# A new front, experts in pairs, and the first batch's context turned two slots later, in an 8-core attention and mixture-of-experts kernel

## The chip, the cores and the metric

The kernel runs on 8 cores of one Trainium2 chip. Each core handles two of the 16 batches, and no core talks to another. The metric is device time in microseconds (us) of the slowest core. TensorE is the matmul engine (PE in the profile; PEld is its weight load), VectorE is DVE, ScalarE is ACT, GpSimd is POOL, and SyncE (SP) issues most of the transfers.

## The reference

```python
# per batch: x is 512 x 128; 16 heads of 8; LoRA rank 8; 8 experts of 256, top 2
n = layernorm(x)
Q, K, V = (n @ W.T + b + n @ A.T @ B.T / 8 for each of q, k, v)
s = Q K^T / sqrt(8) + slope[h] * (pos_k - pos_q)
ctx = softmax(s) @ V
x1 = x + n + rezero * lora_linear(ctx, Wo, bo, Ao, Bo)
m = layernorm(x1)
w = top-2 of softmax(m @ gate_w + gate_b), the other six set to 0
out = x1 + sum_e w[e] * (relu(m @ w1[e] + b1[e]) @ w2[e] + b2[e])
```

## The kernel before

The order of every engine's work is written out by hand, with semaphores between the engines.

**Front.** SP loads x of the first batch (x_in[0]), the LoRA factors and the weights. DVE takes mean and variance of each token, makes the inverse deviation with a bit-trick seed and three Newton steps (token_scales, lines 970 to 979), and normalises (line 997). PE meanwhile runs matmuls on a constant tile, the warmers (keep_warm, line 712; WARM_FIRST 12 of them, then WARM_NORM 8, WARM_TURN 3, WARM_WHOLE 2), and the LoRA products. It then transposes the normalised tokens (xn0, line 537), and project_first computes the first head group's Q and K in three parts: each part is a product with stack_w (line 614) and a K=1 product that adds the slopes (line 615). ACT and DVE turn each part into the three-way split Kst and Qst (lines 850 and 1120). project_whole(m) computes the Q or K of all heads of a batch; ACT splits it (split_hi, lines 857 and 858), POOL takes the remainder (split_lo, line 442), and SP places the pieces of each later head group with transfers (place_group).

**Attention.** A head group has 4 heads. 8 groups (4 of each batch) times 4 query tiles make 32 steps. The loop has 40 slots of two sides. In slot t PE first computes scores of step t with the queries on the partitions, two heads a side (score, line 646), and DVE takes their row maxima (take_max, line 1008), two instructions a slot, 64 in all. After a group's four steps the maxima are transposed (max0 to max7, line 573), negated by ACT, and SP sends them into rows of Qst. Six slots later (LAG) step w = t - 6 is computed again with the keys on the partitions (score_t, line 661) into a ring of three PSUM banks (4, 5 and 7), ACT takes exp (line 880), and weigh (line 682) multiplies with V and accumulates in the context bank (6). weigh runs by unit: unit 2w + side - 3 is one half (256 queries) of a step, four heads side by side, 8 instructions. After each pair of groups ACT copies the context bank out (copy_ctx, line 895), and the first unit of the next pair, units 16, 32 and 48, waits for that copy.

**Small passes.** small_in_slot(t) lists short PE passes by slot. Those of the first batch's end were ctx0_0 and ctx0_1 in slots 25 and 26 (transposing the context; DVE divides by the sum in scale_ctx, lines 1015 and 1016, ahead of the maxima of slots 26 and 27), attn0 in slot 27, out0 in slot 29 (output projection; DVE adds it in add_out, line 1022, ahead of the maxima of slot 30), x2_0 in slot 35 and gate0 in slot 36. They share the ring banks with the score_t tiles up to slot 31. From step 26 the tiles go to DRAIN_BANKS (4, 5, 2, 3), each bank's first use waiting for the last ring tile in it. After the last maxima DVE normalises the result for the experts (slot 32).

**Experts.** hidden(n) is 6 matmuls of 512 columns (lines 705 to 707), ACT applies relu (line 952), expert_out(n) is 16 instructions (line 810) and DVE adds it (line 1084). The order was hidden(n), expert_out(n - 2), for n from 2 to 17, with small passes of the second batch between.

Of the kernel before, what the change touches and what calls it, by code (L numbers as in the profile page):

```python
# [23 lines left out]
ALU = mybir.AluOpType  # L24
# [16 lines left out]
J = 4  # L41
# [9 lines left out]
NEWTON = 3  # L51

# [26 lines left out]
WARM_FIRST, WARM_NORM, WARM_TURN, WARM_WHOLE, WARM_B = 12, 8, 3, 2, 4  # L79
# [23 lines left out]
SMALL_AFTER_HIDDEN = {2: "ctx1_0", 7: "gate1"}  # L103
SMALL_AFTER_OUT = {2: "ctx1_1", 3: "attn1", 4: "out1", 5: "wT0", 6: "x2_1", 7: "b2_0", 10: "wT1", 12: "b2_1"}
# [61 lines left out]
def layer(nc, d, out):  # L166
    with ExitStack() as ctx:
# [30 lines left out]
        first_exp = sb("first_exp", [P, 1])  # L198
        warmer = sb("warmer", [P, S], BF16)
        x_in = [sb(f"x_in{b}", [P, QT, C]) for b in range(B)]  # L200
# [50 lines left out]
        weights_in = sem("weights_in")  # L251
        x_loaded = [sem(f"x{b}_loaded") for b in range(B)]
# [3 lines left out]
        warmer_set = sem("warmer_set")  # L256
# [96 lines left out]
        def _(sp):  # L353
            sp.dma_start(x_in[0][:, :, :], d["x"][0].rearrange("(q p) c -> p q c", p=P)).then_inc(x_loaded[0], 16)
# [43 lines left out]
        def _(pool):  # L398
# [46 lines left out]
            def scales_of_x1():  # L445

                var, y, a, c = (nr[:, i, QT:] for i in range(4))
                pool.wait_ge(x1_seed, NEWTON + 1)
                link = Chain(pool, x1_newton)
                link(pool.tensor_tensor(a, y, y, ALU.mult))  # L450
                link(pool.tensor_tensor(a, a, var, ALU.mult))
                link(pool.tensor_scalar(a, a, -0.5, 1.5, ALU.mult, ALU.add))
                link(pool.tensor_tensor(y, y, a, ALU.mult))
                link(pool.tensor_tensor(c, mv[:, QT:, 0], y, ALU.mult))
                link(pool.tensor_scalar(shift[:, :], c, -1.0, None, ALU.mult))
# [51 lines left out]
        def _(pe):  # L507
# [99 lines left out]

            def project_first(part):
# [5 lines left out]
                pe.matmul(bank, stack_w[:, qk, :], xnT[0][:, cols], start=True, stop=False)  # L614
                pe.matmul(bank, slope_r[:, qk * C:(qk + 1) * C], slope_r[:, 2 * C + cols.start:2 * C + cols.stop], start=False, stop=True)\
                  .then_inc(projected, 1)
# [68 lines left out]

            def hidden(n):
# [66 lines left out]
            for t in range(SLOTS):  # L753
# [4 lines left out]
                for side in range(2):  # L758
# [55 lines left out]
            for n in range(Y_LAG, EXPERTS + Y_LAG):  # L814
                if n < EXPERTS:
                    hidden(n)
                if n in SMALL_AFTER_HIDDEN:
                    pass_small(SMALL_AFTER_HIDDEN[n])
                expert_out(n - Y_LAG)
                if n in SMALL_AFTER_OUT:  # L820
                    pass_small(SMALL_AFTER_OUT[n])
# [3 lines left out]
        def _(act):  # L825
            act.dma_start(ident[:, :], d["ident"]).then_inc(ident_in, 16)
# [3 lines left out]
            act.activation(first_exp[:, :], ident[:, 0:1], ACT.Exp)  # L830
# [52 lines left out]
            def normalise_x1():  # L883
                act.wait_ge(x1_newton, 6)
# [19 lines left out]
            split_hi(0)  # L904

            for t in range(SLOTS):
                w = t - LAG
                b_step = 0 <= w < STEPS
                if t == 28:
                    copy_small("attn0", attnT)  # L910
# [23 lines left out]
                if t == 38:  # L934
                    exp_logits(0)

            act.wait_ge(b_in, 16 * 2)
            for n in range(Y_LAG, EXPERTS):
# [4 lines left out]
                if n == 7:  # L943
                    copy_small("x2_1", xnT[1][:, :])
                if n == 11:
                    copy_weights_turned(1)
# [6 lines left out]
                if n == 7:  # L953
                    exp_logits(1)
# [3 lines left out]
        def _(dve):  # L958
            link = Chain(dve, dve_step)
            dve.memset(warmer[:, :], 1.0).then_inc(warmer_set, 1)  # L960

# [19 lines left out]
            def seed_x1():  # L981
# [7 lines left out]
                for step in range(NEWTON - 1):  # L989
# [107 lines left out]
            dve.wait_ge(x_loaded[0], 16)  # L1097
            token_scales(x_in[0])
# [29 lines left out]
            for t in range(SLOTS):  # L1128
                if t in (26, 27):
                    scale_ctx(0, t - 26)  # L1130
                if t == 30:
                    add_out(0)
# [4 lines left out]
                if t == 32:  # L1137
                    link(dve.memset(beats[:, :, :, :], 0.0))
                    token_scales(X1[0])
                    normalise(X1[0], xn[0], 0)  # L1140
# [6 lines left out]
                if t == 38:  # L1147
                    gate_weights(0)

            for n in range(Y_LAG, EXPERTS + Y_LAG):  # L1150
                if n == 2:
                    scale_ctx(1, 0)
                if n == 7:
                    split_x(1)
                    gate_logits(1)
                if n == 8:
                    add_b2(0, n - Y_LAG - 1)
                    gate_weights(1)
                if n == 13:
# [86 lines left out]
```

## Time and profile before

| | us |
|---|---|
| median of 3 runs | 177.06 |
| lowest and highest | 173.09, 177.22 |
| the profiled execution | 174.66 |
| its slowest core's span, core 4 | 172.8 |
| the other seven spans | 170.8 to 171.4 |

The profile's page shows one execution on its slowest core. The span runs from the first to the last instruction; 1.86 us of the execution's time lie outside it. In the rows below the first number is the start in us from the span's start, the second the length. "x8" counts instructions that were merged.

### The profile page before, as it was taken

Reading aid. Unit: us, or ns where it says so; the run is one execution under the profiler, and the core shown is the slowest. Engines: PE = TensorE matmul, PEld = TensorE weight load, DVE = VectorE, ACT = ScalarE, POOL = GpSimd, SP = SyncE. Lnnn points to the kernel's source line nnn. Section 1 sums busy time; section 2 is a strip of 40 time slices with the busy share of each in tenths; the row PEclk is TensorE's granted clock in tenths of the full one; section 3 lists DMA queues with packets and bytes.
Section 4 is the critical chain, followed back from the end, with each engine's and each line's share of the span. In section 5 each row is a group of like instructions: output and inputs, shape, how many; then the busy total and the mean of one; then the engine's idle time right before and its main releaser. Section 6 shows DMA issues by size and latency. Waiting matters only on the chain.

```text
span 172.8 us, 3407 instructions; the slowest of 8 cores (170.8 to 172.8 us)
## 1 busy us (share of the span) xinstructions
PE 165.2 (96%) x1290; PEld 97.0 (56%) x1290; DVE 126.8 (73%) x286; ACT 106.9 (62%) x206; POOL 33.0 (19%) x47
## 2 busy tenths in 40 slices
PE   6989989999998999899998999999999999999993
PEld 2534545343343343334453335569999978997892
DVE  1796999899998999989899823287278695224434
ACT  3116745899999999997969997323633533633320
POOL 8703528972100951010000100000000000000000
PEclk9999999999999999999999999699999999999999
DMA  3640231503434231401020000000000000100002
GB/s 98 137 113 2 75 97 40 190 4 96 124 87 131 64 92 45 114 13 55 0 72 0 6 4 0 0 0 6 0 0 0 4 0 0 61 0 4 0 0 63
DMA packets 9651, 7.75 MB, mean 45 GB/s; under 512 B 1793, under 2 KB 8129, under 8 KB 9570
## 3 DMA queue, kind: packets, MB, share of 16 engines
q1 hardware_dynamic: 9152, 6.54, 14.1%
q0 software_dynamic: 192, 0.92, 1.6%
q8 instruction: 10, 0.16, 0.4%
q10 hardware_dynamic: 290, 0.07, 0.3%
q14 instruction: 7, 0.06, 0.1%
HBM read 4.12 MB, written 0.52 MB: 27 GB/s over the span
## 4 chain that ended last, share of the span: by engine, by line
PE 79%; DVE 13%; ACT 2%; DMA 2%; issue 1%; DVEq 0%
PE PS L682 18%; PE PS L661 16%; PE PS L810 16%; DVE rowmax L1008 9%; PE PS L705 5%; PE PS L706 5%; PE PS L707 4%; DMA x_in<-in_x 2%; PE PS L542 2%; PE PS L712 2%; PE PS L646 2%; ACT probs L880 2%; PE PS L537 2%; PE PS L614 1%; PE PS L635 1%; PE PS L601 1%
## 5 line engine op out<-in xcount | busy, mean ns | idle before, releaser
L1008 DVE TENSOR_REDUCE rowmax<-PS 128x2 f32<-128x1024 f32 x64 | 73.8, 1217 | 3.8 <-PE PS L646 3.6
L880 ACT ACTIVATE probs<-PS 128x512 f32<-128x512 f32 x128 | 67.5, 596 | 7.5 <-PE PS L661 6.2
L682 PE MATMUL PS<-probs,V 128*32 128x256 f32 x512 | 41.1, 394 | 1.7 <-ACT full L895 1.7
L661 PE MATMUL PS<-Qst,Kst 32*128 32x512 f32 x128 | 37.0, 495 | 0.2 <-DVE full L1016 0.2
L952 ACT ACTIVATE probs<-PS,b 128x512 f32<-128x512 f32 x28 | 19.2, 687 | 21.9 <-PE PS L707 21.5
L646 PE MATMUL PS<-Kst,Qst 32*128 32x512 f32 x128 | 31.9, 493 | 0.0
L1084 DVE SCALAR_TENSOR_TENSOR x_in<-PS,weight,x_in 128x128 f32<-128x128 f32 x56 | 15.8, 344 | 19.2 <-PE PS L810 19.0
L661 PEld LDWEIGHTS PS<-Qst,Kst 32*128 32x128 f32 x128 | 16.2, 181 | 23.9 <-issue 13.3
L810 PEld LDWEIGHTS PS<-w,probs 128*128 128x128 f32 x224 | 26.8, 192 | 1.0
L810 PE MATMUL PS<-w,probs 128*128 128x128 f32 x224 | 27.0, 275 | 0.0
L682 PEld LDWEIGHTS PS<-probs,V 128*32 128x32 f32 x512 | 10.3, 108 | 17.8 <-ACT probs L880 13.4
L705 PE MATMUL PS<-whole_hi,w_hi 128*128 128x512 f32 x32 | 14.6, 456 | 0.0
L646 PEld LDWEIGHTS PS<-Kst,Qst 32*128 32x128 f32 x128 | 12.0, 181 | 3.5 <-DVE rowmax L1008 1.4
L481 POOL TENSOR_TENSOR nm_lo<-nm_whole,nm_hi 16x128 fp32r<-16x128 f32 x8 | 3.6, 446 | 53.5 <-ACT nm_hi L871 53.5
L706 PE MATMUL PS<-whole_lo,w_hi 128*128 128x512 f32 x32 | 13.1, 410 | 0.0
L712 PE MATMUL PS<-warmer 128*128 128x512 bf16 x37 | 11.7, 452 | 1.4 <-DVE warmer L960 1.4
L707 PE MATMUL PS<-whole_hi,w_lo 128*128 128x512 f32 x32 | 13.0, 406 | 0.0
L705 PEld LDWEIGHTS PS<-whole_hi,w_hi 128*128 128x128 f32 x32 | 6.3, 196 | 3.9 <-issue 2.7
L712 PEld LDWEIGHTS PS<-warmer 128*128 128x128 bf16 x37 | 3.7, 113 | 7.0 <-issue 4.3
L707 PEld LDWEIGHTS PS<-whole_hi,w_lo 128*128 128x128 f32 x32 | 6.3, 196 | 1.5
L706 PEld LDWEIGHTS PS<-whole_lo,w_hi 128*128 128x128 f32 x32 | 6.4, 200 | 0.8
L837 ACT ACTIVATE xnT<-PS 128x512 f32<-128x512 f32 x4 | 2.4, 597 | 6.8 <-PE PS L537 6.7
(108 smaller groups left out, 144.1 us busy)
## 6 DMA issues: line engine op xcount, KB each, us to landing
w<-in_w SPq DMA_DIRECT2D x2, 512.0 KB, 4.9
w<-in_w SPq DMA_DIRECT2D x4, 256.0 KB, 3.0
Kst<-whole_hi SPq DMA_DIRECT2D x14, 64.0 KB, 2.1
Qst<-whole_hi SPq DMA_DIRECT2D x14, 64.0 KB, 2.1
x_in<-in_x SPq DMA_DIRECT2D x2, 256.0 KB, 5.1
Kst<-whole_lo SPq DMA_DIRECT2D x7, 64.0 KB, 2.1
Qst<-whole_lo SPq DMA_DIRECT2D x7, 64.0 KB, 2.1
WT<-in_WT SPq DMA_DIRECT2D x1, 256.0 KB, 5.4
```

What stands on the lines that cost most here:

```text
L646: pe.matmul(PS[:, j, :], Qst[b][rows, g, q * P:(q + 1) * P], Kst[b][rows, g, :], start=True, stop=True)\
L661: pe.matmul(st_bank(J * w + i), Kst[b][rows, g, q * P:(q + 1) * P], Qst[b][rows, g, :], start=True, stop=True).then_inc(st_ready, 1)
L682: last = pe.matmul(ctx_bank[32 * j:32 * j + 32, queries], values[:, at:at + 32], probs[:, w % PROBS_RING, j, queries], start=first, stop=l ...
L705: pe.matmul(bank, w1_hi[:, e, cols], x_hi[b], start=True, stop=False)
L706: pe.matmul(bank, w1_hi[:, e, cols], x_lo[b], start=False, stop=False)
L707: pe.matmul(bank, w1_lo[:, e, cols], x_hi[b], start=False, stop=True).then_inc(hidden_ready, 1)
L712: pe.matmul(PS[:, bank, :], warmer[:, 0:P], warmer[:, :], start=True, stop=True)
L810: last = pe.matmul(bank[:, q * C:(q + 1) * C], h(FC * n + c)[:, q * P:(q + 1) * P], w2[:, FC * e + c, :], start=c == 0, stop=c == FC - 1)
L880: act.activation(probs[:, w % PROBS_RING, B_HEADS[i], :], st_bank(n), ACT.Exp)\
L952: act.activation(h(m), hidden_bank(m), ACT.Relu, bias=chunk_bias(m)).then_inc(h_ready, 1)
L1008: dve.reduce_max(rowmax[k % 2][:, 2 * p:2 * p + 2, q], PS[:, 2 * p:2 * p + 2, :], AX_X).then_inc(max_taken, 1)
L1084: last = dve.scalar_tensor_tensor(out=acc[b][:, q, :], in0=PS[:, bank, q * C:(q + 1) * C], scalar=weight[b][:, q, e:e + 1], in1=before[:, ...
```

## The change

- x_in[0] comes in two halves, one from SP's queue and one from ACT's, the latter ahead of ident.
- The first batch's inverse deviation is now a Sqrt on ACT, a reciprocal on DVE and one Newton step. ACT loads the Sqrt table first and the Exp table after.
- The second batch's early scales: one Newton step on DVE (was two), two on POOL (was one).
- Fewer warmers in the front, two new ones ahead of max0; the slope products come ahead of the products with xnT; project_whole(0) is done in halves, the second behind the first scores; project_whole(1) and V each one side later.
- weigh_whole does a step in one go (512 queries) for the first step of a pair of groups and for steps 25 to 31.
- ctx0_0, ctx0_1, attn0, out0 go from slots 25, 26, 27, 29 to 27, 28, 30, 32; add_out(0) behind the last maxima; gate_weights(0) ahead of early_relu(1).
- Experts in pairs: hidden(n), hidden(n+1), expert_out(n-2), expert_out(n-1); gate1, b2_0, wT1 and b2_1 moved to fit.

```diff
-WARM_FIRST, WARM_NORM, WARM_TURN, WARM_WHOLE, WARM_B = 12, 8, 3, 2, 4
+WARM_FIRST, WARM_NORM, WARM_TURN, WARM_MAX, WARM_B = 8, 5, 1, 2, 4
...
-    names = {-1: ["xn0"], 1: ["v0"], 2: ["xn1"], 5: ["v1"], 25: ["ctx0_0"], 26: ["ctx0_1"], 27: ["attn0"],
-             29: ["out0"], 35: ["x2_0"], 36: ["gate0"]}.get(t, [])
+    names = {-1: ["xn0"], 1: ["v0"], 2: ["xn1"], 5: ["v1"], 27: ["ctx0_0"], 28: ["ctx0_1"], 30: ["attn0"],
+             32: ["out0"], 35: ["x2_0"], 36: ["gate0"]}.get(t, [])
...
-SMALL_AFTER_HIDDEN = {2: "ctx1_0", 7: "gate1"}
-SMALL_AFTER_OUT = {2: "ctx1_1", 3: "attn1", 4: "out1", 5: "wT0", 6: "x2_1", 7: "b2_0", 10: "wT1", 12: "b2_1"}
+SMALL_AFTER_HIDDEN = {2: "ctx1_0"}
+SMALL_AFTER_OUT = {2: "ctx1_1", 3: "attn1", 4: "out1", 5: "wT0", 6: "x2_1", 7: "gate1", 8: "b2_0", 11: "wT1", 13: "b2_1"}
...
-V_FROM_SIDE = (2, 10)
+V_FROM_SIDE = (3, 10)
 XN1_SIDE = 5
-WHOLE_FROM_SIDE = {1: 0, 2: 6, 3: 8}
-WARM_SIDES = {4: 2, 12: 2, 13: 2, 14: 2}
+WHOLE_FROM_SIDE = {0: -1, 1: 1, 2: 6, 3: 8}
+WARM_SIDES = {4: 1, 5: 2, 12: 2, 13: 2, 14: 2}
...
+            def weigh_whole(w):
...
+                for j in range(J):
+                    at = 32 * head(g, j) - 16 * (g % 2)
+                    last = pe.matmul(ctx_bank[32 * j:32 * j + 32, :], values[:, at:at + 32], probs[:, w % PROBS_RING, j, :],
+                                     start=first, stop=q == QT - 1 and g % 2 == 1)
+                last.then_inc(probs_used, 2)
...
             keep_warm(WARM_NORM)
             pass_small("xn0")
+            pe.wait_ge(slope_ready, 1)
+            slopes_first(0)
+            slopes_first(1)
             keep_warm(WARM_TURN)
             pe.wait_ge(weights_ready, 3)
-            pe.wait_ge(slope_ready, 1)
 
             pe.wait_ge(small_emptied, small_before("xn0") + 1)
-            for part in range(len(FIRST_PARTS)):
-                project_first(part)
-            project_whole(0)
-            keep_warm(WARM_WHOLE)
+            project_first(0)
+            project_first(1)
+            slopes_first(2)
+            project_first(2)
+            project_whole(0, 0)
...
-                    if 0 <= unit < 2 * STEPS:
+                    if t > STEPS or (t == STEPS and side == 1):
+                        if side == 1 and w <= STEPS:
+                            weigh_whole(w - 1)
+                    elif unit >= 4 * QT and unit % (4 * QT) < 2:
+
+                        if unit % 2:
+                            weigh_whole(unit // 2)
+                    elif unit >= 0:
                         weigh(unit // 2, unit % 2)
+                    if t == QT and side == 0:
+                        keep_warm(WARM_MAX, CTX_BANK)
...
-            act.activation(first_exp[:, :], ident[:, 0:1], ACT.Exp)
+            act.activation(first_exp[:, 1:2], ident[:, 0:1], ACT.Sqrt)
+            act.wait_ge(eps_set, 1)
+            act.wait_ge(moments_taken, 1)
+            act.activation(deviation[:, :], mv[:, 0:QT, 1], ACT.Sqrt, bias=eps[:, 0:1]).then_inc(deviation_ready, 1)
+            act.activation(first_exp[:, 0:1], ident[:, 0:1], ACT.Exp)
...
-            split_hi(0)
...
+                dve.wait_ge(deviation_ready, 1)
+                link(dve.reciprocal(y, deviation[:, :]))
+                link(dve.tensor_tensor(a, y, y, ALU.mult))
+                link(dve.scalar_tensor_tensor(out=c, in0=a, scalar=-0.5, in1=var, op0=ALU.mult, op1=ALU.mult))
+                link(dve.scalar_tensor_tensor(out=y, in0=c, scalar=1.5, in1=y, op0=ALU.add, op1=ALU.mult))
```

## Rows read from the trace of the kernel before

**Rows 1.** The page, part 1: busy time and share of each engine
```profile
PE 165.2 (96%) x1290; PEld 97.0 (56%) x1290; DVE 126.8 (73%) x286; ACT 106.9 (62%) x206; POOL 33.0 (19%) x47
```
**Rows 2.** Spans and granted TensorE clock by core
```profile
core 0: 171.3 us, clock 0.999
core 4: 172.8 us, clock 0.990
```
**Rows 3.** PE by stretch: length, busy (instructions), granted clock, DMA; core 0, then core 4
```profile
110.00:112.00 2.00, 2.00 (x15) 1.00 0.00 0
110.00:112.00 2.00, 2.00 (x6) 0.56 0.00 0
```
**Rows 4.** Timeline of the front, all engines, 0 to 17 us
```profile
2.23 1.28 ACT L830 ACT_TABLE_LOAD   x1 [2.23 <-issue]
...
4.94 0.87 DVE L965 BATCH_NORM_STATS2 stats<-x_in 128x6 f32<-128x128 f32 x4 [3.55 <-DMA x_in<-in_x]
...
5.27 0.84 ACT L833 ACTIVATE slope_r<-slope_in 1x768 fp32r<-1x768 f32 x1 [1.22 <-DMA slope_in<-in_slopes]
...
8.47 1.11 DVE L997 TENSOR_SCALAR xn<-x_in,mv,nr 128x128 f32<-128x128 f32 x4
...
9.73 0.63 PE L537 MATMUL PS<-ident,xn 128*128 128x128 f32 x4 [0.39 <-DVE xn L997]
...
11.13 1.10 PE L614 MATMUL PS<-xnT,stack_w 128*128 128x512 f32 x2
...
14.16 0.38 PE L615 MATMUL PS<-slope_r 1*128 1x256 f32 x1
...
15.96 0.50 PE L646 MATMUL PS<-Kst,Qst 32*128 32x512 f32 x2
```
**Rows 5.** Timeline of DVE through the attention
```profile
16.52 10.27 DVE L1008 TENSOR_REDUCE rowmax<-PS 128x2 f32<-128x1024 f32 x9 [0.86 <-PE PS L646]
...
31.14 5.76 DVE L1008 TENSOR_REDUCE rowmax<-PS 128x2 f32<-128x1024 f32 x5 [0.65 <-PE PS L646]
37.10 17.24 DVE L1008 TENSOR_REDUCE rowmax<-PS 128x2 f32<-128x1024 f32 x15 [0.20 <-PE PS L646]
54.54 1.23 DVE L1008 TENSOR_REDUCE rowmax<-PS 128x2 f32<-128x1024 f32 x1 [0.20 <-PE PS L646]
56.18 17.23 DVE L1008 TENSOR_REDUCE rowmax<-PS 128x2 f32<-128x1024 f32 x15 [0.41 <-PE PS L646]
...
79.37 2.35 DVE L1008 TENSOR_REDUCE rowmax<-PS 128x2 f32<-128x1024 f32 x2
...
82.35 2.35 DVE L1008 TENSOR_REDUCE rowmax<-PS 128x2 f32<-128x1024 f32 x2
...
90.20 0.69 DVE L1022 TENSOR_TENSOR X<-PS,X 128x512 f32<-128x512 f32 x1 [0.29 <-PE PS L542]
```
**Rows 6.** Timeline of PE at a change of group pair
```profile
53.34 0.64 PE L682 MATMUL PS<-probs,V 128*32 128x256 f32 x8 [0.57 <-ACT full L895]
```
**Rows 7.** Timeline of ACT after the last maxima
```profile
96.93 7.05 ACT L880 ACTIVATE probs<-PS 128x512 f32<-128x512 f32 x14
```
**Rows 8.** Timeline of SP's queue: the last piece of group 2, then the first maxima
```profile
24.53 0.59 SPq L346 DMA_DIRECT2D Qst<-whole_lo  x1
...
26.56 0.63 SPq L377 DMA_DIRECT2D Qst<-nm_hi  x1
...
27.23 0.55 SPq L377 DMA_DIRECT2D Qst<-nm_lo  x1
```
**Rows 9.** Chain of work of core 0: start, length, what
```profile
112.72 1.00 PE PS L682 x16
```
**Rows 10.** Chain of work of core 4 in the experts
```profile
150.57 1.78 PE PS L810 x16
152.35 0.23 PE PS L705
...
153.75 1.78 PE PS L810 x16
```

More of the change, by code:

```diff
@@ L51 @@
 NEWTON = 3
+X1_STEPS_BY_DVE = 1
+X1_LINKS = 4 * (NEWTON - X1_STEPS_BY_DVE) + 2
 PARTS = 3
@@ L197, in layer @@
         rezero = sb("rezero", [P, 1])
-        first_exp = sb("first_exp", [P, 1])
+        first_exp = sb("first_exp", [P, 2])
         warmer = sb("warmer", [P, S], BF16)
+        eps = sb("eps", [P, 1])
+        deviation = sb("deviation", [P, QT])
         x_in = [sb(f"x_in{b}", [P, QT, C]) for b in range(B)]
@@ L447, in scales_of_x1 @@
                 var, y, a, c = (nr[:, i, QT:] for i in range(4))
-                pool.wait_ge(x1_seed, NEWTON + 1)
+                pool.wait_ge(x1_seed, X1_STEPS_BY_DVE + 2)
                 link = Chain(pool, x1_newton)
[L450 to L453, printed above, removed]
+                for _ in range(NEWTON - X1_STEPS_BY_DVE):
+                    link(pool.tensor_tensor(a, y, y, ALU.mult))
+                    link(pool.tensor_tensor(a, a, var, ALU.mult))
+                    link(pool.tensor_scalar(a, a, -0.5, 1.5, ALU.mult, ALU.add))
+                    link(pool.tensor_tensor(y, y, a, ALU.mult))
                 link(pool.tensor_tensor(c, mv[:, QT:, 0], y, ALU.mult))
@@ L606, in pass_small, with slopes_first @@
                 filled(last)
+            def slopes_first(part):
+                n, cols = FIRST_PARTS[part]
+                qk = 1 - n
+                pe.matmul(PS[:, FIRST_BANKS[part], cols], slope_r[:, qk * C:(qk + 1) * C],
+                          slope_r[:, 2 * C + cols.start:2 * C + cols.stop], start=True, stop=False)
             def project_first(part):
@@ L613, in project_first @@
                 bank = PS[:, FIRST_BANKS[part], cols]
-                pe.matmul(bank, stack_w[:, qk, :], xnT[0][:, cols], start=True, stop=False)
-                pe.matmul(bank, slope_r[:, qk * C:(qk + 1) * C], slope_r[:, 2 * C + cols.start:2 * C + cols.stop], start=False, stop=True)\
-                  .then_inc(projected, 1)
+                pe.matmul(bank, stack_w[:, qk, :], xnT[0][:, cols], start=False, stop=True).then_inc(projected, 1)
             def project_whole(m, half=None):
@@ L684, in weigh @@
                 last.then_inc(probs_used, 1)
+            def weigh_whole(w):
+                b, g, q = slot_of_step(w)
+                pe.wait_ge(probs_ready, J * (w + 1))
+                first = q == 0 and g % 2 == 0
+                if w % BSTEPS == 0:
+                    pe.wait_ge(v_placed, b + 1)
+                if first:
+                    pe.wait_ge(ctx_copied, w // (2 * QT))
+                values = V32[b][:, q, :, :].rearrange("p h n -> p (h n)")
+                for j in range(J):
[3 more added lines that the diff above has]
+                last.then_inc(probs_used, 2)
             def hidden(n):
@@ L812, in expert_out @@
                 last.then_inc(y_ready, 1)
[L814 to L821, printed above, removed]
+            for n in range(Y_LAG, EXPERTS + Y_LAG, 2):
+                for k in (n, n + 1):
+                    if k < EXPERTS:
+                        hidden(k)
+                        if k in SMALL_AFTER_HIDDEN:
+                            pass_small(SMALL_AFTER_HIDDEN[k])
+                for k in (n, n + 1):
+                    expert_out(k - Y_LAG)
+                    if k in SMALL_AFTER_OUT:
+                        pass_small(SMALL_AFTER_OUT[k])
         @block.scalar
         def _(act):
+            act.dma_start(x_in[0][:, QT // 2:, :], d["x"][0].rearrange("(q p) c -> p q c", p=P)[:, QT // 2:, :]).then_inc(x_loaded[0], 16)
             act.dma_start(ident[:, :], d["ident"]).then_inc(ident_in, 16)
@@ L988, in seed_x1 @@
                 a, c = (nr[:, i, QT:] for i in (2, 3))
-                for step in range(NEWTON - 1):
+                for step in range(X1_STEPS_BY_DVE):
                     link(dve.tensor_tensor(a, y, y, ALU.mult))
@@ L1095, in add_b2, with scales_of_x0 @@
                 dve.wait_ge(small_emptied, small_before(f"b2_{b}") + 1)
-            dve.wait_ge(x_loaded[0], 16)
-            token_scales(x_in[0])
+            def scales_of_x0():
+                for q in range(QT):
+                    dve.wait_ge(x_first_in if q < QT // 2 else x_loaded[0], 16)
+                    last = dve.bn_stats(stats[:, q, :], x_in[0][:, q, :])
+                link(last)
+                for q in range(QT):
+                    last = dve.bn_aggr(mv[:, q, :], stats[:, q:q + 1, :])
+                last.then_inc(moments_taken, 1)
+                dve.wait_ge(moments_taken, 1)
+                var, y, a, c = (nr[:, i, 0:QT] for i in range(4))
+                dve.tensor_scalar(var, mv[:, 0:QT, 1], EPS, None, ALU.add)
+                dve.wait_ge(deviation_ready, 1)
[3 more added lines that the diff above has]
+                link(dve.scalar_tensor_tensor(out=y, in0=c, scalar=1.5, in1=y, op0=ALU.add, op1=ALU.mult))
+            scales_of_x0()
             normalise(x_in[0], xn[0], 0)
@@ L1128, in _ @@
             for t in range(SLOTS):
[L1129 to L1132, printed above, removed]
+                if t in (28, 29):
+                    scale_ctx(0, t - 28)
                 if t < STEPS:
@@ L1137, in _ @@
                 if t == 32:
+                    add_out(0)
                     link(dve.memset(beats[:, :, :, :], 0.0))
```

26 lines of the change are left out of this document (15 added, 11 removed).

## The prediction

> **What bounds the kernel now.** I read the page first. PE is busy 96% of the span [rows 1], but that share mixes stages with different limits, so the chain of waits and the timelines decide. The spans come next: core 4 is 1.5 us longer than core 0 [rows 2], and the stretch table says where. From 110 to 112 us core 4 runs at a granted clock of 0.56 and core 0 at 1.00 [rows 3], so core 4 spends part of its drain at the lower of TensorE's two levels, 1.2 instead of 2.4 GHz, with PE busy in both. That 1.5 us is one core's.
>
> The span has four stages. In the front (0 to 16.5 us) a serial chain runs: x lands (4.94), statistics, scales (to 8.47), normalising (to 9.58), transposing, projections, first scores at 15.96, first maximum at 16.52 [rows 4]. In the attention until 95.5 us DVE sets the pace. Its maxima come 15 in 17.24 us without a gap [rows 5]; with the last one's 1.22 taken off that is 1.144 us each, 2.29 a slot, while PE needs only about 2.0 a slot. What delays DVE there delays everything; what delays PE does so only once its 0.29 a slot is used up. After the last maximum PE and ACT are level: 14 exps in 7.05 us [rows 7] are 0.50 each, 2.0 a slot. The experts, from the end of the last weigh (113.72 on core 0 [rows 9]), are PE back to back.
>
> **Front: removed 2.8 us.** The sum is made on core 4.
> - Landing of x. Two halves of 128 KB on two queues in place of 256 KB. The trace has no split input. It gains between 0 and 0.8 us (the landing counted from the first issue takes over 4 us, mostly not size, with PE, LoRA and weight loads in the same queues); I take 0.3: statistics start at 4.64.
> - Statistics as before: 4.94 to 6.23 is 1.29, so they end at 5.93. Before, eleven dependent operations follow until 8.47, at 0.2 each: 2.2 us. Now one hop to ACT and a Sqrt on 4 columns (0.3, as short ACT instructions take 0.2 and a hop about 0.1), the reciprocal and three operations (0.8): 1.1. Normalising starts at 7.0 and ends at 8.15, against 9.58. Gain so far 1.4.
> - PE. The transposes run 8.3 to 8.9. Before, three warmers followed (0.65) and the product with stack_w began at 11.13, 1.55 after normalising. Now two slope products (0.43 and 0.31) and one warmer (0.21) follow: 8.9 + 0.95 gives 9.85, 1.7 after normalising. That gives back 0.15. The four fewer first warmers change nothing on core 4, whose transposes waited 0.39 for DVE [rows 4].
> - From there to the first maximum it was 16.52 - 11.13 = 5.4. Now PE does 1.10, 0.63, 0.31, 0.63 and one half of project_whole (0.63), 3.3 in all, then scores 0.57: 3.9. One slope product of each early part, half of project_whole and two warmers are out of the way. DVE must have built two parts by then: its work for the second batch is one Newton step shorter (0.6) and ends about 9.4 + 2.3 = 11.7, two builds 1.25: 12.95, before PE gets to the scores at 13.15.
> - First maximum at 13.75 against 16.52: -2.8. Bounds -3.5 (x lands 0.8 early, 0.2 less of waits) and -1.8 (x lands no earlier, ACT is late with slope_r).
>
> At one place a rule weighs against this. The table load of ACT took 1.28 us and on that core first_exp followed as soon as ident was in [rows 4], so I price the second load at 1.28: Sqrt done at 6.2, Exp table 7.5, its dummy 7.7, slope_r (0.84) 8.55, ahead of the slope products at 8.9. The Trainium skill, page "ScalarE: Activation LUTs", section "What ACT_TABLE_LOAD costs", puts 1.38 us of drain beside each 1.28 us load. By that page slope_r would be ready at 9.9 and the first maximum 1.0 later.
>
> **Sides 0 to 13: 0.6 us back.** Half of project_whole(0) now follows the first scores, so ACT's first split starts about 1.5 us later relative to the first scores, the second 1.2 to 1.9 later. SP's queue carries the pieces of groups 1 and 2 ahead of the first maxima: before, group 2's last piece was issued at 24.53 and the maxima's at 27.23 [rows 8], so some 2 us of slack are spent. PE's side 5 now holds xn1 (waiting for V's copy, which is a side later) and two warmers, and max0 has two warmers before it, 0.4 us. DVE already lost 0.87 before the thirteenth maximum at 31.14 (0.65 of it in one wait [rows 5]); I count its idle at 1.5. So +0.6, between 0.2 and 1.5.
>
> **Weigh whole: 0.5 us gained.** At a change of pair PE sat 0.57 us for the copy [rows 6] and DVE then idled 0.20 and 0.41 [rows 5], twice within DVE's part. With the first half left out nothing waits; but the whole step (512 columns: 0.57 doubled less the 0.14 that does not scale, 1.0 us) then stands ahead of the maxima's transpose, and DVE's second wait stays near 0.4. I take 0.26 for each of the two. Bounds: 0 and 0.61 each.
>
> **Context two slots later, out0 behind the maxima: 0.** Count from the end of slot 27's maxima. Before, that was 84.7 (two maxima begun at 82.35), and the last weigh ended 29.0 later (113.72 [rows 9]). Now two scale_ctx of 0.7 each (79.37 and two maxima make 81.66, the next began at 82.35 [rows 5]), which lay before that point, lie behind it, and add_out with its wait (0.69 and 0.29 [rows 5]) is gone from between the maxima: the last maximum ends 10.7 later. PE then meets a new wait. With one tile fewer in the ring its order shifts by one: step 26's first two tiles go to banks 4 and 5, last used by tiles 2 and 3 of step 25 (before, tiles 1 and 2). ACT has attn0 and the context copy (0.5 each) ahead of these, so score_t(26, 1) starts at 10.9. Then, added up: its pair 11.4, weigh_whole(24) 12.4, max7 12.6, pair 13.0, weigh_whole(25) 14.0, out0 (8 instructions, 1.0) 15.0; slots 33 to 35 at ACT's 2.0 each 21.1; x2_0 0.6; slot 36 with gate0 (1.0) 24.5; slot 37 1.9; two hidden 3.0; weigh_whole(31) 1.0: 30.4. Less the 1.4 of scale_ctx that moved, 29.0: no gain. DVE must finish add_out (0.7) and the 5.15 us of normalising by 21.1, starting at 15.1: it does with 0.1 to spare; its cover gone, each slip is paid in full. Bounds -1.2 (no bank wait) and +1.0.
>
> **Experts in pairs: 0.1 us lost.** One cycle of hidden and expert_out is 3.18 us (150.57 to 153.75), and 16 instructions (1.78) with 6 at 0.23 leave nothing for the change between them [rows 10]. So pairs save nothing that I can see. x2_1 and gate1 moved: DVE must add expert 4, then split x, before hidden(8), about level with PE: +0.1, bounds -0.6 and +0.5.
>
> **Sum.** -2.8 + 0.6 - 0.5 + 0 + 0.1 = -2.6 against the profiled execution's 174.66: 172.1. Of core 4's 1.5 us at the lower clock I count half as gone, since seven of eight cores did not have it: 171.3. The profiled execution lies 2.4 below the median of the runs shown and 1.6 above the lowest.
>
> **Rivals.**
> - *The changes add up to more.* The pair stalls vanish wholly (0.7 more), the bank wait does not arise (1.2) or x lands 0.5 earlier. For it: the same timeline shows slack of PE in every slot. Against: ring order and ACT's load. 169.5, over 2% faster.
> - *The transfers give the front back.* SP's pieces of group 1 or the first maxima come late for slots 4 and 6. For it: slack of 2 us spent. Against: the queue was idle from 25.1 to 26.56 [rows 8]. Another 1.2: 172.7.
> - *The second table load holds the slopes.* Price 1.0 as above: 172.3, within 2%.
> - *The clock falls (the other side).* Fewer warmers, and an idle PE of 1.1 us in slot 32. Core 4's fall came in just this stage. If PE runs the front's projections and the first sides at 1.2 GHz, 3.3 us of products take 6.6 and a side of 1.15 takes 2.3, over DVE's 1.144: five sides make 5.5 more, about 9 in all: 180.8. It decides over 2% slower from some three such sides on. Against: in the front warmers and products leave no gap over 1 us.
>
> **How the numbers follow.** Chances: the forecast 0.45, more gain 0.25, transfers 0.13, table 0.08, clock 0.09. The measurement can tell about 2%, 3.5 us. The forecast's -3.4 sits at that edge, so its own range of 169.8 to 173 is split: 0.22 of its 0.45 counts as faster. Faster 0.47, same 0.46 (the rest, transfers, table and 0.02 of the clock's), slower 0.07. The range 168.0 to 175.0 takes in the bounds of the unknown costs (-4.5 and -0.5 of the sum) and leaves out the clock case and the ends of the first rival.
>
> **What would show it.** Right: first maximum at 13.4 to 14.1; a second table load of 1.28 ending before 8; PE waiting about 1 us for ACT ahead of score_t(26, 1); expert cycle pairs of 6.37. Wrong: a first maximum after 15; DVE idle over 2.5 us before the thirteenth maximum; granted clock under 0.9 in a stretch on most cores; pairs under 6.2.

## The result: 178.9 us, slower, and the profile after

| | before | after |
|---|---|---|
| median of 4 runs each, same chip, us | 175.18 | 178.89 |
| lowest and highest | 173.09, 177.22 | 178.65, 179.36 |
| ratio, 95% interval | | 1.033 [1.029, 1.037] |
| slowest core's span in the profiled execution | 172.8 | 176.8 |

The ratios leave out executions in which the cores of one die show a lower granted clock than the others; medians, and the counts of cores below, take in every execution, of the kernel before too.

The spans and mean granted clocks by core of the kernel after come first; they answer to [rows 2].

```profile
core 0: 170.2 us, clock 1.000
core 1: 176.8 us, clock 0.971
...
core 3: 170.2 us, clock 0.990
core 4: 170.3 us, clock 1.000
core 5: 174.9 us, clock 0.961
core 6: 168.0 us, clock 1.000
```

Six cores are shorter than every core before. Two are longer, and the slowest sets the metric. Over the four executions 13 of 32 cores have a clock of 0.996 or more (called undisturbed from here on), and their mean span is 169.4 us. The forecast of 171.3 less the 1.86 outside the span was 169.4 too, but in part by luck: its -2.6 was taken from core 4, half of whose 1.5 us at the lower clock was left in. Taken from the mean span of the undisturbed cores before, 171.0, the same -2.6 gives 168.4, and 1.0 less was gained. None of the four executions consisted of undisturbed cores. The slowest core had 176.8, 177.4, 176.9 and 177.1.

**Three places.** Core 1 shows all of them. The first is the front. This is PE, ACT and DVE of core 1 there (start, length, engine, line, operation):

```profile
1.45 3.60 PE L740 MATMUL PS<-warmer 128*128 128x512 bf16 x8 [1.45 <-DVE warmer L1006]
...
5.32 2.07 PE L746 MATMUL PS<-LB,LA 8*128 8x128 f32 x8 [0.28 <-DMA LB<-in_BT]
...
9.43 1.06 PE L544 MATMUL PS<-ident,xn 128*128 128x128 f32 x4
...
11.76 2.77 PE L628 MATMUL PS<-xnT,stack_w 128*128 128x512 f32 x4
...
17.33 1.23 DVE L1055 TENSOR_REDUCE rowmax<-PS 128x2 f32<-128x1024 f32 x1
```

And the same of core 6, which answers to [rows 4]:

```profile
3.45 0.87 DVE L1148 BATCH_NORM_STATS2 stats<-x_in 128x6 f32<-128x128 f32 x4 [2.06 <-DMA x_in<-in_x]
...
4.74 1.15 PE L746 MATMUL PS<-LB,LA 8*128 8x128 f32 x8
...
5.23 1.28 ACT L877 ACT_TABLE_LOAD   x1
...
6.52 0.20 ACT L877 ACTIVATE first_exp<-ident 128x1 f32<-128x1 f32 x1
...
6.63 0.83 ACT L880 ACTIVATE slope_r<-slope_in 1x768 fp32r<-1x768 f32 x1
...
7.31 0.63 PE L544 MATMUL PS<-ident,xn 128*128 128x128 f32 x4 [0.23 <-DVE xn L1044]
...
8.71 1.53 PE L628 MATMUL PS<-xnT,stack_w 128*128 128x512 f32 x4
...
12.57 5.75 DVE L1055 TENSOR_REDUCE rowmax<-PS 128x2 f32<-128x1024 f32 x5 [0.24 <-PE PS L658]
```

The same eight LoRA products take 2.07 us on core 1 and 1.15 on core 6, the same four products with stack_w 2.77 and 1.53. TensorE of core 1 has not left the lower of its two levels after the eight warmers. The front's row of granted clock reads 1.00 on both cores, so only the durations tell. First maximum: 17.33 and 12.57. The other six cores lie between. Cores 3, 5 and 7 have their LoRA products in 1.15 us and first maxima of 12.96 to 13.95; cores 0, 2 and 4 have 2.07 for the LoRA products but 1.53 or less for those with stack_w, and 14.68 to 14.83.

The second and third place are in this table of core 1 by stretch (length, busy PE and its instructions, granted clock, DMA share, GB/s):

```profile
66.00:70.00 4.00, 4.00 (x48) 1.00 0.10 27
70.00:73.00 3.00, 3.00 (x37) 1.00 0.36 99
73.00:76.00 3.00, 2.52 (x12) 0.75 0.33 98
76.00:80.00 4.00, 4.00 (x37) 0.76 0.07 20
88.00:94.00 6.00, 6.00 (x64) 1.00 0.17 48
94.00:98.00 4.00, 3.03 (x26) 1.00 0.02 6
98.00:106.00 8.00, 8.00 (x39) 0.57 0.01 2
106.00:110.00 4.00, 4.00 (x25) 1.00 0.00 0
```

Twice the clock goes to 0.50 within the stretches, each time behind a wait of PE: 0.48 us near 73.5 and 0.97 near 95.5. PE's timeline of core 1 has the first of the two, at the change of group pair in slot 24 (answers to [rows 6]):

```profile
72.97 0.50 PE L673 MATMUL PS<-Qst,Kst 32*128 32x512 f32 x1
73.95 0.50 PE L673 MATMUL PS<-Qst,Kst 32*128 32x512 f32 x1 [0.48 <-ACT probs L927]
74.17 0.52 PE L658 MATMUL PS<-Kst,Qst 32*128 32x512 f32 x2
74.62 1.94 PE L710 MATMUL PS<-probs,V 128*32 128x512 f32 x8
```

The half weigh (0.57 us of products) is left out there, and PE waits 0.48 us for a ring bank instead of 0.57 for the copy: ACT does the copy ahead of the exp that frees the bank. The whole weigh behind it takes 1.94 us where an undisturbed core takes 1.06. The first change of pair has the same wait of 0.48 on core 5, and there core 5 falls too (0.51 from 52 to 54 us). DVE's waits before its maxima on undisturbed core 0, to be held against the 0.20 and 0.41 of [rows 5]:

```profile
52.97 1.23 DVE L1055 TENSOR_REDUCE rowmax<-PS 128x2 f32<-128x1024 f32 x1 [0.15 <-PE PS L658]
54.70 17.22 DVE L1055 TENSOR_REDUCE rowmax<-PS 128x2 f32<-128x1024 f32 x15 [0.51 <-PE PS L658]
```

The third place is the bank wait that the prediction placed at score_t(26, 1). PE and then DVE of core 6:

```profile
90.30 0.98 PE L673 MATMUL PS<-Qst,Kst 32*128 32x512 f32 x2 [0.97 <-ACT probs L927]
```
```profile
95.03 0.69 DVE L1069 TENSOR_TENSOR X<-PS,X 128x512 f32<-128x512 f32 x1 [4.38 <-PE PS L549]
```

The first is the bank wait; the second is add_out(0), which waits 4.38 us for out0 behind the last maxima (4.4 by the prediction, from 10.7 to 15.1). On core 6 the bank wait costs its length; on core 1 the same wait is followed by 8 us at a clock of 0.57.

A core can also fall with no wait ahead of it. In the kernel before, core 4 fell at 108.4 us with PE busy without a break since 94.5 us; the half weigh of 0.64 us becomes one of 1.08:

```profile
107.36 0.64 PE L682 MATMUL PS<-probs,V 128*32 128x256 f32 x8
107.93 0.50 PE L661 MATMUL PS<-Qst,Kst 32*128 32x512 f32 x2
108.35 1.08 PE L682 MATMUL PS<-probs,V 128*32 128x256 f32 x8
```

### The profile page after: what moved, and what is told of

It is laid out like the page before. It is cut to its first block, busy times and chain, and to the rows that moved or that the text cites. A ratio compares the mean times of both kernels' runs of the same rounds, so it can differ in the third digit from the quotient of the medians.

```text
span 176.8 us, 3235 instructions; the slowest of 8 cores (168.0 to 176.8 us)
## 1 busy us (share of the span) xinstructions
PE 169.2 (96%) x1204; PEld 98.3 (56%) x1204; DVE 125.1 (71%) x278; ACT 108.9 (62%) x209; POOL 34.0 (19%) x51
## 4 chain that ended last, share of the span: by engine, by line
PE 89%; ACT 3%; DMA 2%; issue 1%; DVE 1%; SPq 1%; DVEq 0%; ACTq 0%
PE PS L673 17%; PE PS L850 15%; PE PS L694 13%; PE PS L710 7%; PE PS L733 5%; PE PS L735 4%; PE PS L734 4%; PE PS L658 4%; PE PS L740 4%; ACT probs L927 3%; PE PS L647 3%; PE PS L549 3%; PE PS L628 2%; PE PS L544 2%; DMA LB<-in_BT 2%; PE PS L555 1%
## 5 line engine op out<-in xcount | busy, mean ns | idle before, releaser
L673 PE MATMUL PS<-Qst,Kst 32*128 32x512 f32 x128 | 37.9, 513 | 1.9 <-ACT probs L927 1.9
L673 PEld LDWEIGHTS PS<-Qst,Kst 32*128 32x128 f32 x128 | 16.7, 187 | 26.2 <-issue 12.8
L1131 DVE SCALAR_TENSOR_TENSOR x_in<-PS,weight,x_in 128x128 f32<-128x128 f32 x56 | 15.8, 344 | 18.4 <-PE PS L850 18.2
L694 PE MATMUL PS<-probs,V 128*32 128x256 f32 x352 | 28.3, 393 | 0.0
L850 PEld LDWEIGHTS PS<-w,probs 128*128 128x128 f32 x224 | 26.2, 192 | 1.3 <-issue 0.8
L733 PE MATMUL PS<-whole_hi,w_hi 128*128 128x512 f32 x32 | 13.5, 422 | 0.0
L710 PE MATMUL PS<-probs,V 128*32 128x512 f32 x80 | 13.1, 733 | 0.0
L694 PEld LDWEIGHTS PS<-probs,V 128*32 128x32 f32 x352 | 7.0, 108 | 11.0 <-ACT probs L927 8.3
L734 PE MATMUL PS<-whole_lo,w_hi 128*128 128x512 f32 x32 | 12.6, 394 | 0.0
L740 PE MATMUL PS<-warmer 128*128 128x512 bf16 x29 | 10.9, 501 | 1.4 <-DVE warmer L1006 1.4
L448 POOL TENSOR_TENSOR whole_lo<-full,whole_hi 128x512 fp32r<-128x512 f32 x4 | 5.1, 1274 | 6.7 <-ACT whole_hi L905 6.7
```

Of the source, the lines that this page charges most:

```text
L673: pe.matmul(st_bank(J * w + i), Kst[b][rows, g, q * P:(q + 1) * P], Qst[b][rows, g, :], start=True, stop=True).then_inc(st_ready, 1)
L694: last = pe.matmul(ctx_bank[32 * j:32 * j + 32, queries], values[:, at:at + 32], probs[:, w % PROBS_RING, j, queries], start=first, stop=l ...
L710: last = pe.matmul(ctx_bank[32 * j:32 * j + 32, :], values[:, at:at + 32], probs[:, w % PROBS_RING, j, :], start=first, stop=q == QT - 1 a ...
L740: pe.matmul(PS[:, bank, :], warmer[:, 0:P], warmer[:, :], start=True, stop=True)
L850: last = pe.matmul(bank[:, q * C:(q + 1) * C], h(FC * n + c)[:, q * P:(q + 1) * P], w2[:, FC * e + c, :], start=c == 0, stop=c == FC - 1)
```

## The experiments

**One cause each, on the kernel after.** My theory was that the three places are independent, each with its own cure; the rivals were that the wide products or the new order as such make the clock fall. First the front.

```diff
-WARM_FIRST, WARM_NORM, WARM_TURN, WARM_MAX, WARM_B = 8, 5, 1, 2, 4
+WARM_FIRST, WARM_NORM, WARM_TURN, WARM_MAX, WARM_B = 12, 5, 1, 2, 4
```

> The changed kernel with WARM_FIRST 12 instead of 8. Theory (PE's clock falls or rises late for want of work): all cores raise their clock in the front, the first maximum lies within 0.7 us on all cores at 14 to 15 us (now 12.6 to 17.3), falls at 70 to 78 and 91 to 106 us stay; spans of the best cores 169 to 170.5, the slowest still 174 to 176, time 176 to 178. Rival (the fewer warmers alone are the cause, the later falls follow from the cold start): no falls later, time 171 to 173.

Measured: 175.05 us (174.52 to 175.79), under the 176 to 178 expected. First maxima at 13.64 to 14.42 on all eight cores, against 12.57 to 17.33. The falls later stay: four cores of the profile at 0.88 from 66 to 80 us, six at 0.76 or 0.88 from 90 to 104, and 11 of 32 cores undisturbed. Four more warmers gave 3.8 us.

Next, halves again at the changes of group pair.

```diff
-                    elif unit >= 4 * QT and unit % (4 * QT) < 2:
-
-                        if unit % 2:
-                            weigh_whole(unit // 2)
```

> The changed kernel with the steps at a change of pair again weighed in halves (the wait of 0.57 us is back). Theory (the left-out half takes PE's work away just where it waits): no core falls to the lower clock near 70 us; the falls after 91 us stay; time 176 to 178. Rival (the falls come with any idle gap of half a microsecond): falls near 70 us as often as before.

Measured: 173.81 us (171.73 to 174.16), 31 of 32 cores undisturbed with a mean of 168.9. No core is below 1.00 from 66 to 80 us, one is (0.88) from 90 to 104. The expectation that the falls after 91 us would stay was wrong. Spans of up to 172.4 are left on cores whose granted clock shows no fall; in the profiled execution the longest without a fall are those of cores 0, 5 and 6, whose LoRA products took 2.07 us. The bank wait ahead of score_t(26, 1) is gone as well: PE waits 0.57 us for the copy, and no more behind it. So the left-out half is the largest single loss, 5.1 us, and it has a share in the third place.

Then the bank wait of slot 32: one empty place in the ring at the end of slot 29, so that the order of banks is what it was.

```diff
+        if t == 29:
+            tiles += ['pad0']
```

> The changed kernel with one ring place left empty at the end of slot 29, so that the last tiles lie in the banks as in the kernel before. Theory (the wait of 0.97 us ahead of score_t(26, 1) sets off the fall after 91 us): the wait shrinks to under 0.4 us, falls after 91 us become rare, cores without any fall gain about 0.5 us, time 172 to 176. Rival (out0, the wide weighing or the drain's shape drop the clock): falls after 91 us stay as frequent, time as the changed kernel's 178.9.

Measured: 176.10 us (175.62 to 177.88), 22 of 32 cores undisturbed. The wait shrinks from 0.97 to 0.49 us, not to under 0.4: the ring's order made one half of it, and with the first half of step 24 put back none of it is left (e2). In the profile all cores are at 1.00 from 90 to 104 us; core 5 is still at 0.88 from 66 to 80 and falls to 0.50 in the first sides too, from 16 to 24 us, and one first maximum is at 17.12. The empty place is worth 2.8 us, nearly all through the clock: undisturbed cores have 169.7, no less than the 169.4 without it.

All three together:

> The changed kernel with all three edits: WARM_FIRST 12, halves at a change of pair, one empty ring place. Theory: hardly any core falls to the lower clock, time 171 to 173, 1 to 2.5 us under the kernel before. Rival (something else, such as experts in pairs or the moved passes, costs the time): 175 or more.

Measured: 171.33 us (170.75 to 171.44), 25 of 32 cores undisturbed, none over 169.6. 7.6 us come back, less than 3.8 + 5.1 + 2.8, as the three sizes overlap: each is the change of the slowest of eight cores, and a cure for one place also spares some cores the fall at the next (e2 above). The places are not independent, as my theory had them.

**Missing work or wide products.** e2 leaves both explanations open, since it puts work back and takes the wide product out. Here the whole weigh stays, and the place of the left-out half gets three or four warmers.

```diff
+                        elif t + 1 < STEPS:
+                            ring_free(J * (w + 1))
+                            keep_warm(3, ring_bank(J * (w + 1)))
+                        else:
+                            pe.wait_ge(max_taken, 2 * STEPS - 1)
+                            keep_warm(4, 0)
```

> The changed kernel with WARM_FIRST 12 and warmers in place of each left-out half (3 in the next ring bank, 4 in bank 0 at slot 31); the whole weighing and the ring order stay. Theory (PE's want of work there, not the wide products or the order, drops the clock): falls near 70 and after 90 us become rare, time 171 to 172.5 against 175.05 of e1_front_warm. Rival (the wide weighing or the banks do it): falls as in e1_front_warm, 175.

Measured (with 12 first warmers): 171.62 us (171.48 to 172.53), ratio to before 0.971 [0.968, 0.975], 29 of 32 cores undisturbed; e1, the same without the fillers, had 175.05 and 11 of 32. PE of core 0 at the second change of pair:

```profile
69.80 0.82 PE L740 MATMUL PS<-warmer 128*128 128x512 bf16 x3
70.55 0.71 PE L673 MATMUL PS<-Qst,Kst 32*128 32x512 f32 x2
...
71.42 1.06 PE L710 MATMUL PS<-probs,V 128*32 128x512 f32 x8
```

The same wide product takes 1.06 us instead of the 1.94 of core 1 after. So neither the wide product nor the order makes the falls. The fillers stand in for the missing work and cover PE's wait of 0.48 us as well, and e8 does not tell these two apart. A wait alone does not decide: e2 has a longer one, 0.57 us for the copy, in the same slot, and keeps its clock. Two cores of the profile still fall at about 100 us, with no wait of PE in the 8 us before; the one fall of e2's profile is of the same kind.

**Is it in the kernel before?** The halves left out at the changes of pair, done alone on the kernel before:

> The kernel before with one edit: the first unit at each change of pair left out and the step weighed whole, as in the changed kernel. Theory (leaving that half out is what drops the clock): falls near 54 to 60, 72 to 80 or 93 to 100 us, several cores of eight, time 177 to 180, though at the full clock a core gains 0.5. Rival (it needs the changed front or drain too): no more falls than the kernel before, clean cores 170.5, time not above the kernel before's.

Measured: 177.15 us (175.73 to 184.90, 10 runs), ratio 1.013 [1.003, 1.024], 48 of 80 cores undisturbed against 87 of 120 of the kernel before. The 0.5 us that an undisturbed core was to gain did not come either: their mean is 171.4 against 171.0. A slight loss, much less than the 5.1, and the profile's falls are not at 54 to 80 us. So the left-out half does its full damage only in the changed kernel, and why is open. The falls that this profile does have are earlier. Core 5 of it, PE by stretch and by time:

```profile
20.00:24.00 4.00, 3.81 (x20) 1.00 0.31 87
24.00:26.00 2.00, 1.37 (x7) 1.00 0.40 112
26.00:30.00 4.00, 4.00 (x11) 0.51 0.12 32
```
```profile
25.90 0.27 PE L573 MATMUL PS<-ident,rowmax 128*16 128x128 f32 x1 [0.63 <-DVE rowmax L1027]
26.01 1.02 PE L635 MATMUL PS<-xnT,WT 128*128 128x256 f32 x2
```

PE waits 0.63 us for DVE ahead of max0, in code that is the kernel's before, and is at 0.51 afterwards. The cores of the profile before have the same wait (0.63 us on core 0) and no fall there. The change put two warmers just there. Those two alone, on the kernel before:

```diff
+                    if t == QT and side == 0:
+                        keep_warm(WARM_MAX, CTX_BANK)
```

> The kernel before with one addition: two products of the warmer's kind ahead of the transposes of the first maximum, where PE waited 0.63 us for DVE. Theory (this wait is what drops the clock of the kernel before on about a quarter of its core executions, at 25 to 36 us): the dips at 25 to 36 us are gone, at least 90% of core executions are undisturbed at about 171, and the time is 172.5 to 174 instead of 177. Rival (the dips come from elsewhere, or two products are too few): the time stays at 176 to 177.5 with a quarter of the cores at 174 and above.

Measured: median 173.31 us (173.09 to 176.37, 10 runs) against 176.74 (173.18 to 177.62, 25 runs) of the kernel before. 76 of 80 cores are undisturbed, against 153 of 200, with the same mean span, 171.0: on a core that keeps its clock the two warmers cost nothing and give nothing. The ratio is 1.000 [0.993, 1.007], and in the executions that it takes in 3 of 72 cores are disturbed against 6 of 72. So the gap between the medians lies in the executions that the ratio leaves out; the counts speak for the two warmers, but that they made the gap is not shown. Core 5 again, by stretch and by time:

```profile
24.00:26.00 2.00, 1.91 (x10) 1.00 0.40 111
26.00:30.00 4.00, 4.00 (x21) 1.00 0.12 33
```
```profile
25.19 0.61 PE L712 MATMUL PS<-warmer 128*128 128x512 bf16 x2
```

**What the parts are worth with the clock kept.** The whole new front (12 first warmers), everything behind it as before:

> The new front alone, with 12 warmers ahead of LoRA instead of 8: weighing in halves everywhere, the first batch's context and output projection in their old slots, experts one by one with the second early relu ahead of the gates, all as before. Theory (the front is nearly all that the change gives on an undisturbed core, some 2.3 us, and the parts behind it give 0 to 0.5): undisturbed cores at 168.3 to 169.0, time 170.3 to 171.5. Rival (the pairs or the whole weigh carry part of the gain): undisturbed cores at 169.5 or more, time 172 or more. First maximum at 13.4 to 14.4 on all cores either way.

Measured: 173.86 us (171.39 to 181.32, 10 runs), ratio 0.993 [0.985, 1.002]; 73 of 80 cores undisturbed with a mean of 169.0. The front gives 2.0 us a core. The time missed the 170.3 to 171.5 that I expected, since in six of the ten executions a core was at 172 or more: core 2 of the profile reads 0.73 and 0.50 from 104 to 108 us. PE has no wait there, as on core 4 of the kernel before; the last one ended at 92 us. The same with whole weighs of steps 25 to 31:

```diff
-                    if 0 <= unit < 2 * STEPS:
+                    if t > STEPS or (t == STEPS and side == 1):
+                        if side == 1 and w <= STEPS:
+                            weigh_whole(w - 1)
+                    elif unit >= 0:
```

> e10_front_only with one more part of the change: from the last copy of the context bank on (side 1 of slot 32, and steps 25 to 31), weighing is done a whole step at a time, as in e6_old_slots. Experts stay one by one. e10 and e6 differ by 1.0 us on undisturbed cores, and core 0 of their profiles by 1.3 us between the last maximum and the last weigh (18.2 against 16.9). Theory (all of that is the whole weighs of the last steps, and the pairs of experts give nothing): from the last maximum to the last weigh 16.8 to 17.1, undisturbed cores at 167.8 to 168.3, time 169.8 to 171. In e10 about one core execution in ten fell to the lower clock some ten us after the 0.57 us wait for the copy at slot 32; with the copy passed by a whole step those should be rarer than one in thirty. Rival (the gain is in the pairs, which start two hidden layers ahead of the last weigh): 17.9 or more for that stage, undisturbed cores at 168.7 or more, time 171.3 or more.

Measured: 170.43 us (170.18 to 170.56), ratio 0.970 [0.957, 0.983], all 32 cores undisturbed with a mean of 167.9. On core 0 the stretch from the last maximum to the last weigh is 17.0 us (93.2 to 110.2) against 18.2 (92.8 to 111.0) in e10. PE of e10 in it, two halves:

```profile
97.02 0.64 PE L694 MATMUL PS<-probs,V 128*32 128x256 f32 x8
97.59 0.50 PE L673 MATMUL PS<-Qst,Kst 32*128 32x512 f32 x2
98.02 0.64 PE L694 MATMUL PS<-probs,V 128*32 128x256 f32 x8
98.59 0.50 PE L673 MATMUL PS<-Qst,Kst 32*128 32x512 f32 x2
```

And of e12, one whole step:

```profile
96.09 1.06 PE L710 MATMUL PS<-probs,V 128*32 128x512 f32 x8
97.09 1.45 PE L673 MATMUL PS<-Qst,Kst 32*128 32x512 f32 x4
```

A half costs 0.57 from start to start, a whole 1.00: 0.14 a step, times the seven steps makes 1.0, and the stage is 1.2 shorter. What was expected about the copy was wrong in one point: the first half of the new pair still waits 0.57 us for it in e12, as in e10, and yet no core falls.

With pairs of experts as well, and the first batch's context and output projection in their old slots:

```diff
-    names = {-1: ["xn0"], 1: ["v0"], 2: ["xn1"], 5: ["v1"], 27: ["ctx0_0"], 28: ["ctx0_1"], 30: ["attn0"],
-             32: ["out0"], 35: ["x2_0"], 36: ["gate0"]}.get(t, [])
+    names = {-1: ["xn0"], 1: ["v0"], 2: ["xn1"], 5: ["v1"], 25: ["ctx0_0"], 26: ["ctx0_1"], 27: ["attn0"],
+             29: ["out0"], 35: ["x2_0"], 36: ["gate0"]}.get(t, [])
```

> e4_three with ctx0_0, ctx0_1, attn0 and out0 back in slots 25, 26, 27 and 29, add_out(0) ahead of slot 30's maxima, no empty ring place. The prediction's step (the move is worth 0, between 1.2 gained and 1.0 lost, the wait for the ring bank counted in, which the empty place takes away): e4_three is 0 to 1 us faster, this one 168.6 to 169.6 on cores at the full clock. Rival (the move is a loss): this one under 168.3.

Measured: 170.41 us (170.17 to 170.60), ratio 0.963 [0.961, 0.966], 32 of 32 undisturbed, mean 168.0. It beats both kernels, and undisturbed cores lie under the 168.3 of the rival, by which the move is a loss: against e4 (168.6, with the new slots and the pad) they are 0.6 shorter. Only 0.2 to 0.3 of that lies between first maximum and last weigh (96.3 us on core 0, 96.6 in e4); from the last store's issue to the span's end e4 takes 3.6 us and e6 3.1, and why is open. Against e12 the pairs change nothing. The pairs by themselves, taken out of e4:

> e4_three with the experts one by one again, and x2_1, gate1, b2_0, wT1 and b2_1 where they were. The prediction's step (pairs cost 0.1 us, between +0.6 gained and 0.5 lost): cores at the full clock 168.6 as in e4_three, within 0.4. Rival (pairs save the change between the two kinds of product, 0.09 a pair): cores at 169.2 or more.

Measured: 172.07 us (172.03 to 182.24), ratio 0.973 [0.971, 0.975], cores 169.6 against 168.6, over the 169.2 of the rival, though not for its reason. From the last weigh to the last expert_out it takes 55.4 us, 54.7 in e4 and 54.6 before. In the loop itself two cycles are 6.38 or 6.48 one by one (e10) and 6.49 in pairs (after). The 0.7 is at the start: expert_out(0) begins 2.52 us behind the last weigh instead of 1.87 (e12), as it waits 0.49 us for early_relu(1), ahead of which gate_weights(0) still stands. Pairs cover that move, no more; e12, which leaves both alone, needs neither.

Last, fewer warmers than 12 in the best version:

```diff
-WARM_FIRST, WARM_NORM, WARM_TURN, WARM_MAX, WARM_B = 12, 5, 1, 2, 4
+WARM_FIRST, WARM_NORM, WARM_TURN, WARM_MAX, WARM_B = 10, 5, 1, 2, 4
```

> The best version so far (12 warmers ahead of LoRA, halves at the pair change, context and output projection of the first batch in their old slots, pairs of experts) with 10 warmers ahead of LoRA. Theory (8 leave some cores cold through the front and 12 leave none, and each warmer is time on the path): if 10 are enough, the first maximum comes 0.2 to 0.5 us earlier on all cores and the time is 169.9 to 170.3. Rival (10 are too few on some cores): on those the projections and transposes run at the low level, first maximum at 15 or later, slowest core 171.5 to 174.

Measured: 173.80 us (171.45 to 180.12, 10 runs), ratio 0.999 [0.991, 1.006]. Most cores are at about 167.3, the shortest of all; in the profile six have first maxima at 12.84 to 13.52 and two at 15.51 and 17.85, and in every execution one or more are at 169.7 or above. Core 7 of the profile (172.0), then core 0 (167.3):

```profile
1.45 4.45 PE L740 MATMUL PS<-warmer 128*128 128x512 bf16 x10 [1.45 <-DVE warmer L1002]
5.83 2.07 PE L746 MATMUL PS<-LB,LA 8*128 8x128 f32 x8
```
```profile
1.45 3.82 PE L740 MATMUL PS<-warmer 128*128 128x512 bf16 x10 [1.45 <-DVE warmer L1002]
5.19 1.15 PE L746 MATMUL PS<-LB,LA 8*128 8x128 f32 x8
```

The rival holds: ten are too few on some cores, and one late core is enough.

## Why the prediction failed, point by point

- **The clock, which sank it.** The step was the last of the sum: "Of core 4's 1.5 us at the lower clock I count half as gone, since seven of eight cores did not have it", and 0.09 for the case in which it falls. In the kernel before 47 of 200 cores fall; with eight cores an execution without one is rare, at (153/200) to the eighth 0.12 if they fall independently, and 5 of 25 as counted. The 2.4 us between the profiled execution and the median pointed at this, and it was noted and not used. In the changed kernel 19 of 32 cores fall, and every execution has some. The rival named the right things (fewer warmers, the wait in slot 32). Its 180.8 is near 178.9 partly by luck, as it put all of its 9 us into the front and the first sides: core 1 lost 4.8 there (17.33 against 12.57) and the rest at the two later places. It was argued down with "in the front warmers and products leave no gap over 1 us". In the front it was no gap: the higher level had not been reached when the eight warmers ended. Elsewhere falls followed waits of 0.97 and even 0.48 us.
- **Four fewer first warmers.** "The four fewer first warmers change nothing on core 4": 3.8 us (e1), the second largest term, priced at zero. The transposes' wait for DVE was read as spare time, and what the warmers do besides filling it was not.
- **Weigh whole at the changes of pair.** "With the first half left out nothing waits": PE waits 0.48 for ACT, DVE's two waits are 0.15 and 0.51 against 0.20 and 0.41, and the 0.26 expected of each change was not gained. The maxima behind the second change start 19.20 us after those behind the first (54.70 to 73.90, core 0 after) against 19.06 before; the third change adds the bank wait. With the clock it is 5.1 us lost (e2).
- **Bank wait and add_out.** The wait was forecast at about 1 us before score_t(26, 1), and is 0.97 there. The ring's order, to which it was put down, makes only half of it (e3). From the first maximum to the last weigh it is 97.2 us on core 6 after and on core 0 before, so the attention came out even, but by luck, as a sum of misses. On core 0 it is 97.6 in e10, 96.3 in e12, 96.6 in e4 and 97.1 after. So the sides put 0.3 back, whole weighs in the last steps gave 1.2, where slots were priced at ACT's 2.0 with no gain, the new slots took 0.2 to 0.3, and whole weighs at the changes of pair with the bank wait about 0.5. The clock's part of the wait, 2.8 us (e3), was not in the step's bounds of -1.2 to 1.0.
- **Front.** Forecast first maximum 13.75, gain 2.8. Cores at the higher level from the LoRA products on have 12.57 to 13.95, and e10 gains 2.0 a core, 2.2 having been forecast with the sides. x was the mis-sized term: statistics begin at 3.45 on core 6, where 4.64 was forecast. Most of these 1.2 us is not kept, as the four warmers of e1 and e10 stand in the way (first maxima at 13.34 to 14.42).
- **Second table load.** The load ends at 6.51 and the next ACT instruction starts at 6.52, so slope_r is done at 7.46, ahead of the slope products at 7.87. This rival is out. The Trainium skill, page "ScalarE: Activation LUTs", section "What ACT_TABLE_LOAD costs", adds 1.38 us of drain to a switch; by that, as an estimate, first_exp would start at 7.9, and the trace does not agree.
- **Sides 0 to 13.** DVE idles 1.2 us between the first and the thirteenth maximum of core 0 (29.59 - 14.68 less 12 maxima of 1.144) where 1.5 was forecast. The transfers of that rival cost nothing that shows.
- **Pairs.** 0.1 lost forecast; nothing measured (e6 against e12).

## What to carry to other kernels

Half a microsecond less of products and a wait in their place, which TensorE can afford by the timeline, may still cost several at the lower clock, and on eight cores one such core in four sets most executions. Before taking out filler products, or moving work so that TensorE idles in a new place, look at the spans and clocks of all cores over several executions, and compare the profiled one with the median. Fillers are cheap to try: two ahead of max0 cost nothing on a core that keeps its clock (e9), and three or four at each change of pair brought 175.05 to 171.62 us (e8). Where a core falls with TensorE busy throughout, a wait is not the place to look.

## What the runs showed of the hardware

- A wait of 0.63 us (e7), 0.48 with 0.57 us of products missing (after) and 0.97 (after) is followed by a clock of 0.50 on some cores and not on others of the same execution. After the 0.57 us wait for the copy in slot 24 e2 kept 1.00. Other falls follow no wait: PE had been busy for over 12 us on core 4 before (at 108.4 us) and on core 2 of e10 (at 104.9). The Trainium skill, page "TensorE: Matmul & The Clock Gate", section "A second HAM failure mode: psum-queue depth-cycling", tells of short idle spells, frequent ones, between groups of products as PSUM banks come round, with a clock that swings. The trace of core 1 agrees in kind, with 0.50 behind single waits for ring banks at 73.5 and 95.5 us; the falls without a wait do not fit.
- Eight products of the warmer's kind took 3.60 us on core 1, 0.45 each; once the level was up, on core 6, five took 1.25, 0.25 each. The rise came at different moments on the cores of one execution. The granted clock of the front's stretches reads 1.00 on both, so the front's level is to be read off durations.
- Open: whether it is the missing products or the wait of 0.48 us that matters at the changes of pair; why the left-out half costs 5.1 us in the changed kernel and little in the one before; what makes a core fall with no wait ahead of it; and whether the whole weighs are what spares e12 that fall (e10 has 7 of 80 cores disturbed, in the profile from 104 us, and e12, with the same 0.57 us wait at 92 us, 0 of 32, which is too few to tell).
